# Layer 2's shift spread by VectorE's stream shuffle, and W2 loaded in runs of two rows

## The edit

TensorE's matmuls for the shift, their two banks and the three bf16 parts go. The shift is written once to DRAM as float32 rows and loaded back as 32 rows onto each quarter of 32 partitions, for two chunks at a time; VectorE's stream shuffle then copies one row of a quarter onto its 32 partitions, a group of four channels at a time (112 copies become 128 shuffles, since the second half makes its first chunk's shift itself in place of a 4 MB broadcast load). W2's lots come as two DMAs each, one for each channel of a pair, which read two rows of W2 (1 KB) at a time and write them onto every second partition. The turned weights thus have another order, which ScalarE's copy, VectorE's add and the order of scale2 account for.

```diff
...
-        kept_shifts = nc.dram_tensor("kept_shifts", [1, P * C], fp32, kind="Internal").ap()
-        ones_at = sb("ones_at", [PARTS * PAIRS, PAIRS], bf16)
+        kept_rows = nc.dram_tensor("kept_rows", [P, 2 * P], fp32, kind="Internal").ap()
+        lanes = P // QUADS
+        assert lanes == 2 * GROUPS and CHUNKS == 4
+        shift_rows = sb("shift_rows", [P, BANK])
...
-        t2p = sb("t2p", [PARTS * PAIRS, 2, D], bf16)
...
-        prep_bank1, spread_bank1 = [psum[6]], [psum[7]]
-        prep_bank2, spread_bank2 = [psum[6], psum[4]], [psum[7], psum[5]]
-        prep_bank0 = [psum[6], psum[7]]
+        prep_bank = [psum[6], psum[7]]
...
+        lot_dmas = [2 if phase == 1 else 1 for _, phase, _, _ in all_lots]
+        lot_uses = {lot: sum(dmas for home, dmas in zip(homes[:n + 1], lot_dmas) if home == homes[n])
+                    for n, lot in enumerate(all_lots)}
...
+        def row_loads(half, k):
+            return 16 * QUADS * (CHUNKS * half // 2 + k // 2 + 1)
...
-                src = (W1[c, :, bass.ts(j, P)].rearrange("c i d -> i c d") if phase == 0 else
-                       W2[c, bass.ts(j, P), :].rearrange("c d i -> d c i"))
-                sp.dma_start(raw[home][:, :, :], src).then_inc(raw_loaded[home], 16)
+                if phase == 0:
+                    sp.dma_start(raw[home][:, :, :], W1[c, :, bass.ts(j, P)].rearrange("c i d -> i c d")
+                                 ).then_inc(raw_loaded[home], 16)
+                else:
+                    rows = W2[c, bass.ts(j, P), :].rearrange("(pair two) (d r) i -> two d pair (r i)", two=2, r=2)
+                    for two in range(2):
+                        sp.dma_start(raw[home][two::2, :, :].rearrange("p (pair r) i -> p pair (r i)", r=2),
+                                     rows[two]).then_inc(raw_loaded[home], 16)
...
+            def load_rows(half, pair):
+                if half + pair == 0:
+                    sp.wait_ge(rows_kept, 16)
+                else:
+                    sp.wait_ge(spread_copied, spreads(half, 2 * pair - 1, LAST_G))
+                rows = kept_rows.rearrange("(row two) e -> row (two e)", two=2)[bass.ts(pair, lanes), :]
+                for quad in range(QUADS):
+                    sp.dma_start(shift_rows[bass.ts(quad, lanes), :], rows).then_inc(rows_loaded, 16)
...
-                    if half > 0 and j == 1:
-                        n = P * C // PIECES
-                        for p in range(PIECES):
-                            sp.wait_ge(last_stored[p], 16 * half)
-                            sp.dma_start(spread[:, p * n:(p + 1) * n],
-                                         kept_shifts[:, p * n:(p + 1) * n].to_broadcast([P, n])
-                                         ).then_inc(shifts_loaded, 16)
+                    if half == 0 and j == 1:
+                        sp.wait_ge(bn2_worked, 1)
+                        sp.dma_start(kept_rows[:, :], prm2[0]).then_inc(rows_kept, 16)
+                    if j == 2:
+                        load_rows(half, 0)
...
-                for k in range(2, CHUNKS):
-                    load_lots(half, 1, k, 0, LOTS)
+                load_lots(half, 1, 2, 0, RAW + MORE)
+                load_rows(half, 1)
+                load_lots(half, 1, 2, RAW + MORE, LOTS)
+                load_lots(half, 1, 3, 0, LOTS)
...
-            def spread_shifts(half, k, g, banks):
-                if type(k) is not int or spreads(half, k, g) > len(banks):
-                    pe.wait_ge(spread_copied, spreads(half, k, g - len(banks)))
-                for n in range(GC // 2):
-                    pair = g * GC // 2 + n
-                    mm = nc.tensor.matmul(banks[g % len(banks)][:, n * 2 * P:(n + 1) * 2 * P],
-                                          ones_at[:, pair:pair + 1].to_broadcast([R2, P]),
-                                          t2p[:, :, bass.ts(k, P)], start=True, stop=True)
-                mm.then_inc(spread_made, 1)
...
+                    pe.wait_ge(prep_copied, items(0, 0, LAST_J, LAST_G))
...
                     if not is_loaded(half, 1, 0):
-                        prep(half, 1, 0, g, prep_bank1)
-                    if half == 0 and g == 0:
-                        pe.wait_ge(bn2_ready, 1)
-                    if half == 0:
-                        spread_shifts(half, 0, g, spread_bank1)
+                        prep(half, 1, 0, g, prep_bank)
                 squeeze_tile(half, LAST_J, LAST_T, nothing, first_of_phase2)
                 for k in range(LAST_J):
                     expand_tile(half, k, 0, nothing)
                     def next_of_phase2(g):
-                        if g == 0:
-                            pe.wait_ge(spread_copied, spreads(half, k, LAST_G))
-                        prep(half, 1, k + 1, g, prep_bank2)
-                        spread_shifts(half, k + 1, g, spread_bank2)
+                        prep(half, 1, k + 1, g, prep_bank)
...
-                nc.scalar.activation(wt[:, g * BANK:(g + 1) * BANK], banks[g % len(banks)][:, :],
-                                     ACT.Copy).then_inc(prep_copied, 1)
+                made = banks[g % len(banks)][:, :]
+                place = wt[:, g * BANK:(g + 1) * BANK]
+                if phase == 1:
+                    made = made.rearrange("p (c r d two) -> p c two r d", c=GC // 2, r=2, two=2)
+                    place = place.rearrange("p (c two r d) -> p c two r d", c=GC // 2, r=2, two=2)
+                nc.scalar.activation(place, made, ACT.Copy).then_inc(prep_copied, 1)
...
-                def keep_shifts(g):
-                    if half == 0 and k == 0 and g == 4:
-                        act.wait_ge(spread_copied, spreads(0, 0, LAST_G))
-                        act.dma_start(kept_shifts[:, :], spread[0:1, :]).then_inc(shifts_kept, 16)
-                output_tile(half, k, 0, keep_shifts)
+                output_tile(half, k, 0, nothing)
...
-            def copy_shifts(half, k, g, banks):
-                dve.wait_ge(spread_made, spreads(half, k, g))
-                if half == 0 and type(k) is int and k == 1 and g == 0:
-                    dve.wait_ge(shifts_kept, 16)
-                nc.vector.tensor_copy(shifts[:, :, g * GC:(g + 1) * GC],
-                                      banks[g % len(banks)][:, :].rearrange("p (c d) -> p d c", c=GC)
-                                      ).then_inc(spread_copied, 1)
+            def spread_shifts(half, k, g):
+                if g == 0:
+                    dve.wait_ge(rows_loaded, row_loads(half, k))
+                    if half > 0 and k == 0:
+                        for p in range(PIECES):
+                            dve.wait_ge(last_stored[p], 16 * half)
+                nc.vector.stream_shuffle(shifts[:, :, g * GC:(g + 1) * GC],
+                                         shift_rows[:, :].rearrange("p (c d) -> p d c", c=GC),
+                                         [k % 2 * GROUPS + g] * lanes).then_inc(spread_copied, 1)
...
-                    if t == 0 and half > 0 and type(k) is int and k == 0:
-                        dve.wait_ge(shifts_loaded, 16 * PIECES)
-                    elif t == 0:
+                    if t == 0:
                         dve.wait_ge(spread_copied, spreads(half, k, g))
                     dve.wait_ge(group_made, products(half, 1, k, t, g))
-                    nc.vector.tensor_tensor(out_tile(half, k, t)[:, :, g * GC:(g + 1) * GC],
-                                            mm_bank[g % MM_BANKS][:, :].rearrange("p (c d) -> p d c", c=GC),
-                                            shifts[:, :, g * GC:(g + 1) * GC], ALU.add).then_inc(group_taken, 1)
+                    place = out_tile(half, k, t)[:, :, g * GC:(g + 1) * GC].rearrange("p (d r) c -> p d r c", r=2)
+                    shift = shifts[:, :, g * GC:(g + 1) * GC].rearrange("p (d r) c -> p d r c", r=2)
+                    nc.vector.tensor_tensor(place, mm_bank[g % MM_BANKS][:, :].rearrange(
+                        "p (c r d) -> p d r c", c=GC, r=2), shift, ALU.add).then_inc(group_taken, 1)
                     if spread_next and g > 0:
                         dve.wait_ge(group_taken, products(half, 1, k, t, g - 1) + MM_BANKS)
-                        copy_shifts(half, k + 1, g - 1, spread_bank2)
+                        spread_shifts(half, k + 1, g - 1)
                 if spread_next:
                     dve.wait_ge(group_taken, products(half, 1, k, t, LAST_G) + MM_BANKS)
-                    copy_shifts(half, k + 1, LAST_G, spread_bank2)
+                    spread_shifts(half, k + 1, LAST_G)
...
+                    step(nc.vector.tensor_copy(scale2.rearrange("p (r d two) -> p two d r", r=2, two=2),
+                                               g_.rearrange("p (two d r) -> p two d r", two=2, r=2)))
                 elif n == 9:
-                    step(nc.vector.tensor_tensor(b, b, be, ALU.add))
-                elif n - 10 < PARTS:
-                    step(nc.vector.tensor_copy(part_bf[n - 10], b))
```

(71 more changed lines are left out.)

## What the kernel has to compute

```python
h = jnp.einsum('bdc,cid->bci', x, W1) + b1[None]          # W1: 64 x 128 x 512
h = (h - m1[None]) * (g1[None] * jax.lax.rsqrt(v1 + EPS)[None]) + be1[None]
h = jax.nn.relu(h)
y = jnp.einsum('bci,cdi->bcd', h, W2) + b2[None]          # W2: 64 x 512 x 128
y = (y - m2[None]) * (g2[None] * jax.lax.rsqrt(v2 + EPS)[None]) + be2[None]
w = jax.nn.sigmoid(jnp.transpose(y, (0, 2, 1)))           # b x 512 x 64, float32
```

## The kernel as it stood

| what | before |
|---|---|
| time, median of 3 (lowest to highest) | 723.83 us (722.5 to 727.05) |
| the profiled execution's own time | 723.28 us |
| its span | 721.5 us |
| TensorE (PE) busy | 688.2 us, 95% of the span |
| VectorE (DVE) busy | 492.2 us, 68% |
| ScalarE (ACT) busy | 417.3 us, 58% |
| GpSimd (POOL) busy | 408.1 us, 57% |
| data moved by DMA | 224.13 MB, mean 311 GB/s |
| granted TensorE clock, mean | 0.993 |

### Its profile

The page is one execution under the profiler, slowest core; times in us unless marked ns, Lnnn a source line. Parts: engine busy times, 40 slices in busy tenths (PEclk is TensorE's granted clock), DMA queues, the critical chain, the costliest instruction groups (busy, mean ns, idle before and its releaser), DMA issues.

```text
span 721.5 us, 15133 instructions
## 1 busy us (share of the span) xinstructions
PE 688.2 (95%) x6116; PEld 679.8 (94%) x6116; DVE 492.2 (68%) x704; ACT 417.3 (58%) x612; POOL 408.1 (57%) x318
## 2 busy tenths in 40 slices
PE   2999999999999999999999999899999999999992
PEld 2999999999998999999998999899999999999992
DVE  2569997785566787888866555455554788787872
ACT  1556556456777676666664544344477666666662
POOL 1677787787897344262406786888888525261000
PEclk9999999999999999999999999999999999999997
DMA  9999998998867598998799889879894499898387
GB/s 321 277 297 322 371 343 306 359 360 318 272 247 256 197 351 296 354 342 296 283 407 374 329 304 421 317 292 422 354 347 135 159 326 353 281 349 298 159 331 297
DMA packets 125527, 224.13 MB, mean 311 GB/s; under 512 B 4561, under 2 KB 104465, under 8 KB 104465
## 3 DMA queue, kind: packets, MB, share of 16 engines
q1 hardware_dynamic: 113696, 139.15, 57.4%
q10 hardware_dynamic: 11762, 84.02, 29.0%
HBM read 139.23 MB, written 83.92 MB: 309 GB/s over the span
## 4 chain that ended last, share of the span: by engine, by line
PE 83%; DMA 8%; DVE 3%; SPq 2%; ACT 1%; POOL 1%; issue 0%; ACTq 0%
PE bank L460 30%; PE bank L446 27%; PE bank L397 13%; PE bank L413 11%; DMA raw<-L_rec_W 5%; DMA slot<-r_x 4%; PE bank L423 3%; DVE raw L728 2%; DVE h L719 1%; SPq L238 1%; SPq L271 0%; ACT h L581 0%; POOL raw L345 0%; SPq L259 0%; DVE t2p L838 0%
## 5 line engine op out<-in xcount | busy, mean ns | idle before, releaser
L446 PE MATMUL bank<-turned,wt 128*128 128x128 f32 x2048 | 272.9, 276 | 2.2 <-ACT turned L549 1.5
L446 PEld LDWEIGHTS bank<-turned,wt 128*128 128x128 f32 x2048 | 250.1, 193 | 4.6 <-ACT turned L549 3.6
L357 POOL COPY packed<-slot 128x512 f32<-128x512 f32 x168 | 195.7, 1169 | 93.8 <-PE bank L397 46.0
L460 PE MATMUL bank<-wt,h 128*128 128x128 f32 x2048 | 245.8, 275 | 0.0
L460 PEld LDWEIGHTS bank<-wt,h 128*128 128x128 f32 x2048 | 236.8, 192 | 1.4
L549 ACT ACTIVATE turned<-bank 128x512 f32<-128x512 f32 x256 | 152.2, 595 | 113.3 <-PE bank L397 113.2
L719 DVE TENSOR_TENSOR h<-bank,h 128x512 f32<-128x512 f32 x192 | 132.0, 691 | 107.5 <-PE bank L446 106.7
L770 DVE TENSOR_TENSOR slot<-bank,spread 128x512 f32<-128x512 f32 x224 | 154.9, 692 | 51.6 <-PE bank L460 49.9
L559 ACT ACTIVATE wt<-bank 128x512 f32<-128x512 f32 x192 | 114.5, 597 | 118.9 <-PE bank L413 111.2
L587 ACT ACTIVATE slot<-slot 128x1024 f32<-128x1024 f32 x112 | 115.3, 1052 | 43.7 <-DVE slot L770 43.7
L345 POOL TENSOR_TENSOR raw<-raw,s2t 128x1024 f32<-128x1024 f32 x40 | 75.6, 1904 | 83.8 <-DMA raw<-L_rec_W 83.7
(11 more groups left out here) (59 smaller groups left out, 269.9 us busy)
## 6 DMA issues: line engine op xcount, KB each, us to landing
slot<-r_x SPq DMA_DIRECT2D x64, 1024.0 KB, 10.5
out<-slot ACTq DMA_DIRECT2D x56, 1024.0 KB, 7.3
raw<-L_rec_W SPq DMA_DIRECT2D x68, 512.0 KB, 8.0
kept_w<-wt ACTq DMA_DIRECT2D x16, 1024.0 KB, 7.2
wt<-kept_w SPq DMA_DIRECT2D x16, 1024.0 KB, 5.0
out<-spread ACTq DMA_DIRECT2D x8, 1024.0 KB, 7.5
spread<-L_rec_W SPq DMA_DIRECT2D x12, 512.0 KB, 11.5
turned<-L_rec_W SPq DMA_DIRECT2D x8, 512.0 KB, 8.6
```

The lines of the kernel that those rows point to most:

```text
L357: nc.gpsimd.tensor_copy(packed_of(half, j, t, g)[:, :, :], x_tile(half, t)[:, :, g * GC:(g + 1) * GC].rearrange("p d c -> p c d")).then_in ...
L446: mm = nc.tensor.matmul(mm_bank[g % MM_BANKS][:, c * P:(c + 1) * P], wt_c[:, g * GC + c, :], turned[g % 2][:, c, :], start=True, stop=True)
L460: mm = nc.tensor.matmul(mm_bank[g % MM_BANKS][:, c * P:(c + 1) * P], h[:, g * GC + c, t * P:(t + 1) * P], wt_c[:, g * GC + c, :], start=Tr ...
```

## Expected

TensorE was taken to bound the kernel where the change acts; removing its spread matmuls gives 21.1 + 1 = 22 us, less 1 us for waits: 723.8 - 21 = 703 us, range 696 to 713.

## Measured

Slower: a run takes 2.5% more time than it did.

The changed kernel takes 742.9 us (median of 4 runs, 741.0 to 744.4) against 723.6 us for the kernel before, measured beside it: a ratio of 1.0253, with a 95% interval of 1.023 to 1.0276. It is slower by 2.5%, where 703 us had been forecast. The profiled execution has a span of 741.8 us (721.5 us before), with a mean granted clock of 0.974 (0.993).

A forecast was written before the change was run, and what follows sets the result against it.

The forecast's parts named there:

- if it costs the same: Output phases' second tiles: a shuffle priced like the 682 ns copy, beside a 692 ns add, makes 1.37 us a group on VectorE.
- way to a loss: Output chunks: shuffle with mask takes 1.5 us or more, VectorE needs 46 us for 39.1, about 765 us; slower's chance 0.06.
- the lag: Second tile: VectorE's 1.37 us a group against TensorE's 1.33, 16 x 0.04 = 0.6 us, made up in the next first tile.
- I take off 1 us for new small waits: Whole kernel: 1 us taken off the 22 us gain, leaving 723.8 - 21 = 703 us.
- idle enough: Second half's first phase: VectorE has room for the 16 shuffles there; no cost counted.
- only 1 of 3.5 us was counted: First half's last first-phase tile: 16 groups' matmuls go, but GpSimd is busy 28.73 of 32.20 us, so about 1 us gained.
- counted as nothing: W2's longer runs, with the dropped 4 MB broadcast, should make the same stores take less time; nothing counted for them.

## Review

### Why the prediction was wrong

**What was right.** The prediction held that TensorE sets the pace of the output phase, and that without the spread matmuls a group in a chunk's second tile (the tile beside which the next chunk's shift is made) would take TensorE 1.33 us in place of 1.55, worth 21 us in six such tiles. The gain is there once VectorE keeps up: with the shuffle reading its 512 values one after another, and with the shift rows loaded earlier, the kernel took 706.0 us, against 724.0 for the kernel before and 703 forecast. A second tile then took 20.7 us in place of 24.0, about 20 us in six. This variant leaves the shifts of a group in another order than the reference wants, so that it shows the time and isn't a finished kernel.

**The step that failed: "if it costs the same".** The prediction priced the shuffle at the 682 ns of the copy it replaces. It took 1081 ns. An add and a shuffle then follow each other every 1.58 us on VectorE (0.61 from add to shuffle, 0.97 from shuffle to add), TensorE would be ready every 1.33, and so the second tiles took 24.5 us instead of 24.0: the whole 21 us were lost in a new bound. This is the main cause of the outcome: putting the shuffle's read in order, and nothing else, took the changed kernel from 742.9 to 716.0 us, 26.9 us, with a shuffle of 733 ns. The same follows from the other side: with a shuffle of 2.5 us (it read in order, but wrote with a step of 256 bytes for every element) the second tiles took 43.4 us.

**Why the shuffle is long.** The copy read a bank of accumulators, the shuffle reads on-chip memory, both with neighbouring elements 512 bytes apart. Run alone on VectorE, the shuffle takes 1024 ns with that step and 720 ns when it reads in order; the mask's load is about 0.01 us. A plain copy with the same steps takes 677 ns from on-chip memory and 691 ns from a bank, so that neither the step nor the memory by itself brings a copy to 1024 ns: it is the shuffle together with the stepped read. A shuffle that reads a bank wasn't run. The two lines look alike in the diff, and the prediction took over the price of one for the other. Inside the kernel the shuffle takes 1081 ns, 57 more than alone; of this difference the cause stays open.

**The break-even was not worked out.** The prediction's way to a loss was a shuffle of 1.5 us or more, set against the chunk's old length of 39.1 us. The change's own target was the tighter limit: with 1.33 us for a group and 0.61 for the add, 0.72 us are left from a shuffle's start to the next add. The prediction added durations, 682 and 692 ns, to 1.37 us for a group; but an instruction starts before the last has ended, and with a shuffle of 733 ns an add and a shuffle took 1.21 us. So at the price it assumed there would have been no lag at all. It called the lag 0.6 us for a tile, which the four product banks take up; with 1.58 us it is 16 x 0.25 = 4 us, which they don't.

**The term that was mis-sized: "I take off 1 us for new small waits".** The late shift rows cost 13.2 us: loaded ahead of the last chunk's x, and all else left, the kernel took 729.7 us in place of 742.9. The change had put these small loads (64 KB four times) behind four x loads of 1 MB in the same queue, and they landed 12.0 us after the last of them was issued; issued ahead of the x loads they landed, in the second half, after 1.9 us. VectorE waited 12.8 us in the second half and 3.0 us in the first, and with it the adds that stood behind the shuffle in its order; TensorE stopped for 9.5 us in the second half for full product banks, and then worked for some 4 us at a granted clock of 0.50. The prediction had called VectorE idle enough there. It was, in busy time; what counted was an in-order wait.

**A third cost that nobody had in the sum.** Around the end of the second tiles TensorE stood still for about half of 4 us, waiting for VectorE, and after five of the six its granted clock was 0.50 (1.2 GHz) for some 3 us. The next first tile then took 16.1 us in place of the 14.5 us which the same tiles take at a granted clock of 1.00 in the run with earlier rows: 1.6 us, five times in this execution. With the shuffle's read alone put in order no tile of the output phase shows it. With the long shuffle it comes in some tiles and not in others after the same waits; what decides that stays open.

**What was near.** For the first half's last first-phase tile only 1 of 3.5 us was counted, since GpSimd is nearly full there: with the earlier rows it took 32.2 us in place of 32.9. W2's half of the change was counted as nothing: on its own it took 726.5 us against 724.2, a ratio of 1.0039 (1.0016 to 1.0063).

**What doesn't quite close.** The two costs are 13.2 and 26.9 us, together 40.1; with both taken away the time fell by 36.9. The gap of 3.2 us is no more than the 95% intervals of these runs, about 2 us to either side of each, leave open. One part is seen in the profiles: the second half's first three chunks are 2.3 us longer with both taken away than with the read in order alone, 1.7 of it in the second chunk, where the granted clock was 0.50 from 444 to 447 us in the one and 1.00 in the other.

### What to carry to other kernels

When work moves from the engine that sets the pace to one with time to spare, work out the break-even for one instruction first: the new pace of the old bound, less what the other engine already does in that period. A price may only be carried over from a row with the same operation, the same memory and the same step between elements, and what a pair of instructions costs is read from the distance of their starts. A small load that an in-order engine will wait for is issued ahead of the large ones, and a control that swaps an operation can bring a collision of its own, as the plain copy here did.

### What the runs showed of the hardware

- A shuffle of 128x512 float32 takes 716 ns in order, 1024 ns when it reads with a step of 512 bytes, and 2.5 us (in the kernel) when it writes with a step of 256 bytes; four neighbours at a time, then a step, cost nothing (720 ns).
- A plain copy within on-chip memory takes 427 ns in order and 677 ns with the kernel's steps, alone; beside GpSimd's multiply it took 1.7 to 2.2 us, and the multiply 2.26 us in place of 1.90. The Trainium skill's page "SBUF — State Buffer" (Who interferes with whom) says that a VectorE instruction in a mode that uses two ports, which a plain copy can enter, and a GpSimd instruction shut each other out, and that a VectorE instruction outside these modes with at most one input in on-chip memory doesn't contend; the copy's rows agree with the first, though no run shows its mode, and the shuffle's steady 1.05 to 1.12 us in the output phase with the second.
- Where TensorE waited for VectorE for about half of 4 us, its granted clock fell to 0.50 (1.2 GHz) for some 3 us in five tiles of the changed kernel, and stayed at 1.00 in other tiles; each fall cost the next tile 1.6 us.
